# Second attention layer: context products ahead of the input's in the opening, GpSimd's root one step earlier, third expert's load held back

## The edit

In the opening, TensorE, ScalarE and VectorE take the context's two key and two value products ahead of the input's statistics and its two query products; the value products were last before. GpSimd takes the keys' root ahead of the input's, and six gather-adds stand between the input's root and the queries'. In the loop, GpSimd's root for the next batch's input (xc) moves from step 3 to step 2, so two gather-adds of the batch's loop stand ahead of it instead of three. In the expert stage, GpSimd waits for six transposed tiles before it loads the third expert's weights and the first matrix.

```diff
--- before.py
+++ after.py
@@ -132,10 +132,10 @@
 ORDER_PREP1 = ["sc", "T0", "T1", "P0", "P1", "k0", "k1", "P2", "xc", "xn", "sx", "T2", "T3", "S0", "S1", "P3",
                "S2", "P4", "S3", "r", "P5", "k2", "k3", "S4", "S5", "S6", "S7", "v"]
 BEGIN1 = dict(
-    pe=["T0", "T1", "P0", "P1", "T2", "T3", "P2", "P3", "S0", "S1", "S2", "S3", "S4", "S5", "P4", "S6", "S7", "P5", "v"],
-    act=["sc", "T0", "T1", "sx", "P0", "P1", "T2", "T3", "k0", "k1", "P2", "P3", "k2", "k3"],
-    pool=["xc", "P1", "P3"],
-    dve=["sc", "xc", "xn", "P0", "sx", "P1", "P2", "k0", "k1", "P3", "S0", "S1", "S2", "S3", "r", "k2", "k3", "S4", "S5", "P4", "S6", "S7", "P5"])
+    pe=["T0", "T1", "P0", "P1", "P2", "P3", "T2", "T3", "P4", "S0", "S1", "P5", "S2", "S3", "S4", "S5", "S6", "S7", "v"],
+    act=["sc", "T0", "T1", "P0", "P1", "k0", "k1", "sx", "T2", "T3", "P4", "P5", "k2", "k3"],
+    pool=["P1", "xc", "P5"],
+    dve=["sc", "P0", "P1", "P2", "P3", "xc", "xn", "sx", "k0", "k1", "P4", "S0", "S1", "P5", "S2", "S3", "r", "k2", "k3", "S4", "S5", "S6", "S7"])
 ORDER_POST1 = ["a0", "a1", "b0", "b1", "c0", "c1", "d0", "d1", "e", "f0", "f1", "g0", "g1", "h0", "h1"]
 SIDE0 = dict(
     pe={0: ["<+S7", "<o0", "o1"], 1: ["<o2"], 2: ["<o3", "<S0", "S2"], 3: ["x0"], 4: ["<S4", "<x1", "S6", "g"], 5: ["<S1", "S3"],
@@ -153,7 +153,7 @@
          13: ["S6", "S7", "h0"], 15: ["<h1", "v"]},
     act={0: ["sc"], 1: ["b0", "T0", "b1"], 3: ["T1", "c0"], 4: ["sx", "c1"], 5: ["P0", "P1"], 6: ["k0", "k1", "T2"], 7: ["T3"],
          8: ["f0", "P3", "f1"], 9: ["P4"], 10: ["g0", "k2"], 11: ["k3"], 12: ["g1"]},
-    pool={3: ["xc"], 4: ["P1"], 6: ["d1"], 8: ["P4"]},
+    pool={2: ["xc"], 4: ["P1"], 6: ["d1"], 8: ["P4"]},
     dve={0: ["a0", "sc", "a1"], 1: ["b0"], 2: ["xc"], 3: ["P0", "xn"], 4: ["<b1"], 5: ["<sx"], 6: ["<P1", "<d0", "P2"],
          7: ["<k0", "<k1", "d1", "P3", "e"], 9: ["<f0", "<P4", "f1", "S0", "S1"], 10: ["r", "S2"], 11: ["<k2"],
          12: ["<S3", "S4", "k3"], 13: ["<S5", "S6", "S7"], 14: ["<h0"], 15: ["<P5", "h1"]})
@@ -1524,6 +1524,7 @@
                 landed(e)
             for i in range(SENT, QT * TOPK):
                 plan.send_last(nc, shared, i)
+            pool.wait_ge(x_ps, 6)
             load(NR)
             load_matrix(0)
             landed(NR)
@@ -1821,11 +1822,11 @@
 
         block = es.enter_context(nc.Block())
 
-        K_Q_V = [(0, 0, 2), (0, 1, 3), (1, 2, 0), (1, 3, 1), (2, 0, 0), (2, 1, 1)]
+        K_V_THEN_Q = [(0, 0, 2), (0, 1, 3), (2, 0, 0), (2, 1, 1), (1, 2, 0), (1, 3, 1)]
         K_V_Q = [(0, 0, 2), (0, 1, 3), (2, 0, 0), (1, 2, 0), (1, 3, 1), (2, 1, 1)]
 
         def products_of(b):
-            return K_Q_V if b.n == 0 else K_V_Q
+            return K_V_THEN_Q if b.n == 0 else K_V_Q
 
         def squared_of(b):
             return [k for k, (m, _, _) in enumerate(products_of(b)) if m < 2]
@@ -2111,7 +2112,7 @@
                     shared.add_rows(nc, pool, *divmod(added[0], ROWS))
                     added[0] += 1
 
-            before = {"P1": 4, "xc": 0, "P3": 4}
+            before = {"P1": 0, "xc": 0, "P5": 6}
             for piece in BEGIN1["pool"]:
                 add_next(before[piece])
                 pool_prep(pool, b0, piece)
```

## The computation

```python
x = x + tanh(g_xattn[0]) * causal_attention(layernorm(x), ctx, ctx)
x = x + tanh(g_ffn[0]) * experts_top8_of_32(layernorm(x))      # capacity-limited
n = layernorm(x)
q = rms_norm(n @ w_q.T + b_q, g_q)           # needs the finished input
k = rms_norm(ctx @ w_k_img.T + b_k_img, g_k_img)   # needs the context alone
v = ctx @ w_v_img.T + b_v_img                      # needs the context alone
x = x + tanh(g_xattn[1]) * (softmax(q @ k.T / sqrt(32)) @ v @ w_o.T + b_o)
x = x + tanh(g_ffn[1]) * (layernorm(x) @ ternary(weight).T + bias)
```

## The kernel as it stood

| quantity | value |
|---|---|
| time, median of 3 runs | 1468.58 us (1466.63 to 1468.65) |
| profiled execution: time / span | 1468.7 us / 1466.9 us |
| TensorE busy | 1298.7 us (89%) |
| VectorE busy | 938.6 us (64%) |
| ScalarE busy | 896.2 us (61%) |
| GpSimd busy | 517.4 us (35%) |
| mean granted TensorE clock | 0.959 |

### Profiler output for the unedited kernel

The page is one execution under the profiler, slowest core; times in us unless marked ns, Lnnn a source line. Parts: engine busy times, 40 slices in busy tenths (PEclk is TensorE's granted clock), DMA queues, the critical chain, the costliest instruction groups (busy, mean ns, idle before and its releaser), DMA issues.

```text
span 1466.9 us, 39175 instructions
## 1 busy us (share of the span) xinstructions
PE 1298.7 (89%) x11501; PEld 838.0 (57%) x11502; DVE 938.6 (64%) x2347; ACT 896.2 (61%) x1845; POOL 517.4 (35%) x537
## 2 busy tenths in 40 slices
PE   4999999559899999999999999468899999999984
PEld 3677777335555666655566666235565665656652
DVE  4699897645546656656555633256687787878853
ACT  4777876335556666665566666236766776767661
POOL 2036555663334433321000001565544544552000
PEclk9999999779999999999999999789999999999997
DMA  3036454597888676766766545765655645643000
GB/s 103 31 136 224 171 191 155 206 334 258 286 293 275 237 239 222 248 212 213 242 216 219 183 147 146 145 109 80 101 81 88 113 72 96 104 68 75 15 12 18
DMA packets 96135, 233.47 MB, mean 159 GB/s; under 512 B 11808, under 2 KB 11808, under 8 KB 91424
## 3 DMA queue, kind: packets, MB, share of 16 engines
q0 software_dynamic: 33712, 113.79, 30.9%
q1 hardware_dynamic: 62320, 118.34, 24.3%
HBM read 140.84 MB, written 91.24 MB: 158 GB/s over the span
## 4 chain that ended last, share of the span: by engine, by line
PE 51%; DMA 10%; issue 7%; DVE 5%; POOL 3%; SPq 2%; ACT 1%; DVEq 1%; POOLq 0%; ACTq 0%
PE bank L1613 18%; PE bank L1848 10%; PE bank L1637 9%; DMA xs<-y_tiles,slot_ix 5%; PE bank L1601 4%; PE bank L299 3%; PE bank L319 2%; PE bank L413 2%; DMA xg<-x_slots 2%; POOL xs L709 2%; PE bank L1624 1%; PE bank L281 1%; PE bank L1854 1%; DMA x_slots<-blank 1%; DMA room<-y_tiles,slot_ix 1%
## 5 line engine op out<-in xcount | busy, mean ns | idle before, releaser
L1613 PE MATMUL bank<-wh,xT 128*128 x1280 | 343.4, 331 | 5.8 <-DVE hp L1728 4.6
L709 POOL DMA_INDIRECT xs<-y_tiles,slot_ix x120 | 192.0, 1600 | 217.9 <-DMA y_tiles<-ysb 98.7
L1613 PE MATMUL bank<-wl,xT 128*128 x640 | 211.7, 331 | 0.0
L1718 DVE SCALAR_TENSOR_TENSOR hv<-bank,sg 128x192 f32<-128x192 f32 x160 | 57.1, 357 | 228.0 <-ACT sg L1672 176.1
L1687 ACT ACTIVATE ysb<-bank,xg 128x512 f32<-128x512 f32 x160 | 109.9, 687 | 117.6 <-PE bank L1637 117.6
L1613 PEld LDWEIGHTS bank<-wh,xT 128*128 128x128 f16 x1280 | 126.5, 99 | 85.1 <-issue 15.8
L1666 ACT ACTIVATE xT<-bank 128x1024 f16<-128x1024 f16 x160 | 162.6, 1016 | 18.0 <-PE bank L1601 17.8
L1637 PE MATMUL bank<-wh,hT 128*128 x480 | 156.1, 380 | 0.6 <-ACT hT L1679 0.3
L1848 PE MATMUL bank<-w_hi,halfT 128*128 128x512 f16 x384 | 127.9, 396 | 30.2 <-DVE accb L1965 28.3
L1508 POOL DMA_DIRECT2D raw<-in_experts_dram x30 | 16.8, 560 | 342.0 <-DVE wl L1744 341.6
L334 ACT ACTIVATE l_probs<-bank,l_bias 128x256 f32<-128x256 f32 x256 | 118.6, 471 | 30.1 <-DVE l_bias L368 29.7
(11 more groups left out here) (282 smaller groups left out, 3059.9 us busy)
## 6 DMA issues: line engine op xcount, KB each, us to landing
xg<-x_slots SPq DMA_DIRECT2D x160, 272.0 KB, 2.8
y_tiles<-ysb SPq DMA_DIRECT2D x160, 256.0 KB, 2.5
raw<-in_experts_dram POOLq DMA_DIRECT2D x30, 1280.0 KB, 7.5
x_slots<-blank SPq DMA_DIRECT2D x33, 272.0 KB, 3.7
xs<-in_x_dram SPq DMA_DIRECT2D x8, 512.0 KB, 5.4
cbuf<-in_ctx_dram SPq DMA_DIRECT2D x8, 512.0 KB, 4.4
stage<-in_mats_dram POOLq DMA_DIRECT2D x4, 1024.0 KB, 7.7
room<-in_ctx_dram SPq DMA_DIRECT2D x8, 512.0 KB, 6.4
```

Of the source, the lines that this page charges most:

```text
L709: return nc.gpsimd.indirect_dma_start(to, None, self.y_tiles[0 : (MT + 1 - k) * P, :], ix, compute_op=ALU.add)
L1613: last = nc.tensor.matmul(bGU[t.place % 2][:, 0:GU], xT[:, t.place % 2, xo + c * P : xo + (c + 1) * P], wp[:, bass.ds(w, 1), c * GU : (c + ...
```

## Measured

Faster: a run takes 0.95% less time than it did.

The kernel after took 1451.77 us (1449.55 to 1456.44, 3 runs) against 1468.58 us before: a ratio of 0.9905, 95% interval 0.9877 to 0.9933. In a later set of more executions it took 1458.46 us against 1466.42 us, a ratio of 0.9948 (0.9929 to 0.9966).

What follows compares the result with a forecast made beforehand. The prediction took attention's start to be bound by batch 1's serial gather-adds, ending near 999 us either way, and the loop by GpSimd's root behind a third gather-add. Sum: 1 - 5 - 1.5 = -5.5 us, so 1463 us, range 1456 to 1469.

Steps and rivals of the forecast that it cites:

- the loop's term: Loops of batches 0 to 5: one gather-add less ahead of GpSimd's root, about 0.8 us each, minus 5 us.
- The opening's term: Opening: context products fill TensorE's 16.38 us gap, the input's root starts about 1 us later; plus 1 us in all.
- The weights' term: Start of the expert stage: weights held back leave the tiles' loads free, later loads and blanks meet them; minus 1.5 us.

## Looking back

### Why the prediction was wrong

The prediction named 1463 us, from plus 1 us for the opening, minus 5 us for the root in the loop and minus 1.5 us for the weights. The direction was right; the measured 1451.77 us lies below the range of 1456 to 1469 us. The later set's 1458.46 us lies inside it, so the loop's term accounts for a part of the miss and the low times of the first three executions, whose cause was not found, for the rest.

**The main cause of the gain is the move of GpSimd's root (the reciprocal root that normalizes the next batch's input) from step 3 to step 2 of the loop.** With that move alone the kernel took 1456.32 us against 1465.25 us, a ratio of 0.9932 (0.9906 to 0.9958). The whole change, run again beside more executions of the kernel before, gave 0.9948 (0.9929 to 0.9966).

**The step that failed is the size of the loop's term, "about 0.8 us each, minus 5 us"; with the root's move alone it measured 8.9 us.** The mechanism was as forecast: the root stood behind a third gather-add that it didn't need. Its price was taken from one batch, from TensorE's 1.43 us of idle time behind the root, and marked down because some batches seemed bound elsewhere. Summed over the loops, the same wait of TensorE is 7.5 us in the kernel before (the view of TensorE's waits from 950 to 1345 us: total, times, longest; the operation at L2037 is VectorE's next one behind the one that takes the root, and TensorE's transposes at L1854 wait for it):

```profile
PE bank L1854 <- DVE a L2037: 7.5, 4, 2.5
```

It stands in four of the six loops, with 1.43, 1.98, 2.47 and 1.65 us: two loops do lack it, but the batch that was read had the smallest of the four. Two more traces with the root at step 3 have 5.2 us each, and none with the root at step 2 has any. The wait of VectorE, which stands between the root and TensorE, was not looked up either: 19.6 us in all, 0.85 us of it in the opening and 2.6 to 3.9 us in each of the six loops of batches 0 to 5, and with the root at step 2 it waits 3.1 to 3.2 us in all. The third gather-add cost more than its own 1.55 us, because GpSimd also stood idle in front of it, 0.6 to 1.8 us in each loop: in batches 1, 3 and 4 until the third step's exponentials (1.62 us in batch 4, where TensorE then idled 2.47 us), in batches 0 and 5 until an earlier gather-add had landed. Of the 16.4 us of VectorE's waiting that went away, about 9 us came back as time.

TensorE's whole idle time from batch 1's variance to batch 7's is on average 21.9 us in the three traces with the root at step 3 and 15.7 us in the five with it at step 2, 6 us less; the rest of the 8.9 us is not traced to a wait. From batch 0's variance to batch 7's, which takes in all six loops, the early root saves 6 us on average with the old opening (390.4 to 384.5 us, two traces each) and 11 us with the new one (390.4 to 379.6 us, one trace and three).

**The opening's term held within the opening; at the end the runs do not resolve it.** The prediction had plus 1 us, because the last value product drains after batch 0's gather-adds have landed, and no use for the earlier start of attention, because batch 1's gather-adds end the wait in step 2 of batch 0. From the last tile's copy to batch 0's root the four traces with the new order need 37.4 to 38.6 us, the four with the old one 36.6 to 37.2 us: 1.2 us more on average. With the new order alone the kernel took 1468.13 us against 1465.25 us (1.0022, 0.9994 to 1.0049); with the early root in both, the new order took 0.9930 and the old one 0.9932 of the kernel before's time. Counted from the last tile's copy, attention's first products start about 4 us earlier (58.3 to 59.5 us behind it against 62.6 to 64.0 us), and TensorE then stands 10.8 to 13.5 us in step 2 of batch 0, where the old order has 1.0 to 3.2 us. From batch 0's variance to batch 1's all eight traces need 47.1 to 48.9 us, in either order. The chain of gather-adds exists because they take the two halves of a batch in turn, and each one adds onto rows that the last one of its half wrote: one issued at 988.24 us landed 4.94 us later, and VectorE's statistics started 0.02 us after that. The Trainium skill, "DMA: Bandwidth & Descriptors", section "Rules for kernel authors", says that an accumulating DMA has to wait for the semaphore of an earlier DMA on the same bytes. The kernel does so; no run here lets two of them overlap on the same rows.

**The weights' term did not reach the end.** The first tiles do gain the forecast 1.5 us (the sixth tile's copy at 322.84 us against 324.32 us), but by the twentieth tile (384.7 against 383.3 us) they have lost them again; the prediction had expected them to last. The other traces say the same: from the first tile's copy to the twentieth's the four with the wait need 77.8 to 81.3 us, the four without it 77.2 to 79.9 us. With the wait alone the kernel took 1467.96 us against 1465.25 us (1.0017, 0.9997 to 1.0037).

**What stays open.** The parts by themselves give about 0.993 to 0.995, the first three executions of the whole gave 0.9905. In the first pair of traces the expert stage ended 6.3 us earlier, and that start varies from 908.3 to 915.4 us over eight traces; it is not a gain that a run could tie to the change. The two traces of the whole change, 8.1 us apart in their spans, do not part there (909.0 and 909.9 us): they part by 5.4 us from batch 0's variance to batch 7's and by 2.8 us behind that, where the granted clock is 0.90 in the faster one and 0.85 in the slower. Why the first executions lay low together was not found. Whether the opening's order and the early root act on each other is open too: the traces have the 6 and 11 us told above, and a granted clock of 1.00 with both against 0.97 with the early root alone from batch 3's variance to batch 5's, but the medians, 0.9930 against 0.9932 and 0.9948 against 0.9954, do not show these 5 us. Nor is it settled whether the weights' wait costs a little: the ratio is 0.2% higher with it in each of three pairs (alone against before, with the root against the root alone, the whole against the opening with the root), and no one pair resolves it.

### What to carry to other kernels

Look at what stands ahead of a small result in an engine's own order: a tiny operation that the busiest engines wait for should not queue behind background work that is itself released by a later step. To price such a wait, sum it over all its occurrences and all the engines that stand behind it, and expect that part of it returns as time (here about 9 of 16.4 us), rather than read one gap on one engine. And an early start pays nothing where the next stop is set by a serial chain that begins at the same time as before.

### What was not expected of the hardware

The expert stage's end varies by 7 us between single executions of four kernels whose code is the same there (the last tile's copy starts between 908.3 and 915.4 us), so one pair of traces is no measure of a change of a few us in that stretch.

The idle time that the opening moved has a price at its end, which is seen in the stretches of the kernel after (length; busy time and instructions of TensorE, its weight loads, VectorE, ScalarE and GpSimd; granted TensorE clock; DMA share; GB/s):

```profile
984.00:996.00 12.00, 0.50 (x8) 0.23 (x5) 3.16 (x8) 0.81 (x4) 7.45 (x6) 0.72 0.68 97
996.00:1000.00 4.00, 3.97 (x11) 1.51 (x12) 2.96 (x6) 2.90 (x9) 2.20 (x3) 0.56 0.71 92
1000.00:1004.00 4.00, 4.00 (x37) 2.77 (x35) 2.31 (x5) 2.73 (x9) 1.82 (x3) 1.00 0.69 108
```

TensorE was nearly idle for 12 us, and the granted clock of the next 4 us is 0.56, most of it at the lower of its two levels: the key product there took 4.46 us, and a product of the same shape 2.59 us at 1002.92 us, where the clock is 1.00. So TensorE comes out of that wait some 1.9 us later, by this estimate, than the wait alone would have it. The kernel before has a like loss after a shorter wait: after 2.33 us of idle time its product at 1001.17 us starts at the higher level and falls to the lower one within a few of its matmuls, with a granted clock of 0.66 in the 4 us from 1001 us and 4.2 us up to the end of its last matmul. So the loss tells nothing against the new order.
